# First attention: split keys and queries are laid out by transfers through DRAM, with 97-row scores and one bank for side products

**Profile.** One profiled execution on the slowest core, in us unless ns is written; L12 is line 12 of the kernel. 1 busy time (PEld: TensorE's weight loads), 2 busy tenths in 40 slices (PEclk: granted clock), 3 DMA queues, 4 the chain that ended last, 5 costly groups with the idle time before them and its releaser, 6 DMA issues.

```text
span 1011.9 us, 16254 instructions
## 1 busy us (share of the span) xinstructions
PE 928.4 (92%) x5784; PEld 762.8 (75%) x5784; DVE 616.1 (61%) x1378; ACT 514.7 (51%) x1268; POOL 484.7 (48%) x509
## 2 busy tenths in 40 slices
PE   6999989889998999989899899899998989989798
PEld 4676767789895678956589688799975679856698
DVE  2666768541778857689631466333778847798540
ACT  3666666654664326643455343664663327632662
POOL 2644657365453424545458144084543325455373
PEclk8999999999999999999999999899999999999999
DMA  9100000000362003310000200020460004200000
GB/s 346 41 1 2 2 1 1 1 2 1 125 218 85 1 1 125 126 63 1 1 21 1 84 2 1 3 92 22 151 255 1 1 22 146 84 1 1 1 11 32
DMA packets 15027, 52.49 MB, mean 52 GB/s; under 512 B 1507, under 2 KB 4067, under 8 KB 13796
## 3 DMA queue, kind: packets, MB, share of 16 engines
q1 hardware_dynamic: 14948, 51.46, 14.7%
HBM read 50.41 MB, written 1.05 MB: 51 GB/s over the span
## 4 chain that ended last, share of the span: by engine, by line
PE 73%; DVE 15%; ACT 5%; issue 3%; POOL 2%; DMA 0%; SPq 0%; DVEq 0%; ACTq 0%; POOLq 0%
PE ps L895 7%; PE ps L919 6%; PE ps L822 5%; PE ps L824 5%; PE ps L862 5%; PE ps L851 4%; PE ps L730 4%; PE ps L717 3%; PE ps L649 3%; PE ps L650 3%; PE ps L651 3%; PE ps L692 3%; PE ps L630 3%; PE ps L631 3%; PE ps L632 3%
## 5 line engine op out<-in xcount | busy, mean ns | idle before, releaser
L895 PE MATMUL ps<-arena,hT 128*128 128x512 f32 x256 | 120.1, 613 | 19.8 <-ACT hT L1246 19.8
L919 PE MATMUL ps<-arena,pT_all 128*128 128x256 f32 x512 | 116.4, 380 | 7.3 <-ACT pT_all L1305 5.9
L493 POOL TENSOR_TENSOR arena<-arena,rinv 128x640 f32<-128x640 f32 x64 | 80.4, 1256 | 82.9 <-DVE rinv L1443 82.5
L518 POOL TENSOR_TENSOR prob<-prob,rinv 128x512 f32<-128x512 f32 x32 | 49.5, 1547 | 134.3 <-DVE rinv L1639 134.3
L919 PEld LDWEIGHTS ps<-arena,pT_all 128*128 128x128 f32 x512 | 94.8, 190 | 20.5 <-ACT pT_all L1305 6.8
L485 POOL TENSOR_TENSOR rstd<-var,neg_half 128x1 f32<-128x1 f32 (+1 forms) x56 | 35.4, 633 | 152.0 <-DVE var L1458 152.0
L895 PEld LDWEIGHTS ps<-arena,hT 128*128 128x128 f32 x256 | 48.5, 194 | 73.2 <-issue 48.1
L1312 ACT ACTIVATE prob<-prob 128x512 f32<-128x512 f32 x32 | 20.2, 630 | 162.5 <-DVE prob L1627 162.5
L1198 ACT ACTIVATE arena_r<-ps,cols 128x256 fp32r<-128x256 f32 x128 | 66.4, 519 | 60.2 <-PE ps L632 60.1
L537 POOL TENSOR_TENSOR arena_r<-arena,arena_r 128x512 fp32r<-128x512 f32 x64 | 83.8, 1331 | 13.2 <-ACT arena L1199 13.2
L461 POOL TENSOR_TENSOR vacc<-vacc,vpart 128x256 f32<-128x256 f32 x60 | 44.1, 734 | 89.9 <-ACT vpart L1281 89.6
(11 more groups left out here) (162 smaller groups left out, 2417.2 us busy)
## 6 DMA issues: line engine op xcount, KB each, us to landing
ring<-in_heads_dram SPq DMA_DIRECT2D x64, 512.5 KB, 3.4
w<-in_w_dram SPq DMA_DIRECT2D x8, 1024.0 KB, 7.4
x<-in_x_dram SPq DMA_DIRECT2D x1, 1024.0 KB, 10.2
lnb<-in_lnb_dram SPq DMA_DIRECT2D x4, 256.0 KB, 8.8
ring<-in_wp_dram SPq DMA_DIRECT2D x1, 1024.0 KB, 5.2
out_dram<-x SPq DMA_DIRECT2D x4, 256.0 KB, 2.2
arena<-in_kinT_dram SPq DMA_DIRECT2D x1, 960.0 KB, 7.8
brow<-in_brow_dram SPq DMA_DIRECT2D x1, 768.0 KB, 11.4
```

The source lines that it names most:

```text
L493: g.tensor_tensor(w, w, rinv[:, n % 2, 0:2].unsqueeze(2).broadcast_to([P, 2, KEYS0]), ALU.mult)\
L895: last = mm(ps[:, half, :], hT[:, k, d, 0:P], A[:, d, b // 2, cols_of, sl, :].rearrange("p r s k -> p r (s k)"), start=(d == 0), stop=(d = ...
L919: last = mm(ps[:, 6, 0:D], pT[:, k, c, :], VW[:, b, c, :], start=(c == 0), stop=(c == PAIRS - 1))
```

**Starting point.**

- three executions: 1010.99, 1011.54, 1011.92 us, median 1011.54 us
- span of the profiled execution: 1011.9 us
- busy: TensorE 928.4 us (92%), VectorE 616.1 us, ScalarE 514.7 us, GpSimd 484.7 us
- 40 to 80 us: TensorE busy 37.0 us, VectorE 26.4 us, ScalarE 26.1 us, GpSimd 18.6 us, granted clock 1.00
- 20 to 40 us: TensorE busy 18.0 us, granted clock 0.75
- 10 to 20 us: DMA share 1.02, 423 GB/s, granted clock 0.81
- load of the row biases (brow): 11.4 us from issue to landing
- load of x: 10.2 us from issue to landing
- store of an output tile: 2.2 us from issue to landing

**Computes.**

```python
h = concatenate([ctx (4,64,256), x (4,256,256)], axis=1)   # 320 keys
q = (x @ q_w + q_b).reshape(4, 256, 16, 16)                # 16 heads of 16
kv = (h @ kv_w + kv_b).reshape(4, 320, 16, 16, 2)
attn = einsum('bkhd,bnhd->bhkn', q, k) / 16
attn = softmax(where(mask, attn, -inf))                    # mask: 64 context keys
out = einsum('bhkn,bnhd->bkhd', attn, v) @ out_w + out_b + x
out = rmsnorm(out, postnorm_w)
x = gelu(out @ mlp_w1 + mlp_b1) @ mlp_w2 + mlp_b2 + x
```

**Change tried.** Keys and queries, still split, are stored to DRAM and loaded back into the rows that the scores need. K0 and Q0 hold half a batch (8 heads) each, twice. Query rows of the two heads of a pair stand in the same 96 rows, in two planes `e`: 16 rows of a head and 16 rows of zeros in each block of 32; keys have both heads in each block. Row 96 is the mask for the keys and one for the queries. A score is thus a product of 97 rows for each head. The spreading products, the mask product and ScalarE's copies are gone. The scale and the negation are put into the query weights. All four `base` and all three `values_of` of the first batch are done before the first step; later ones stand at steps 0, 2, 8, 10, 12 and 14 and use bank 7. The loads of the first head weights wait for the last score, as Q0 lies under their ring.

```diff
         def base0_out(t):
+            bank = 7 - t if t < 4 else 7
+            return ps[:, bank, 0:S] if t % 2 else ps[:, bank, 0:KEYS0]
...
+            def spread0(b, m):
+                q = 2 * b + m
+                for w, (spare, at) in enumerate(((spare_k, slice(0, KEYS0)), (spare_q, slice(KEYS0, KEYS0 + S)))):
+                    sp.wait_ge(hl_ready, 2 * q + w + 1)
+                    sp.dma_start(spare[b, m].rearrange("c p n -> p c n"), HL[:, m, :, at].bitcast(F32))\
+                        .then_inc(hl_out[w], 16)
+                if b >= 1:
+                    sp.wait_ge(s0_ps, 16 * (b - 1) + 8 * m + 8)
+                if q == 0:
+                    sp.wait_ge(mask_ready, 1)
+                    sp.wait_ge(consts_ready, 1)
+                sp.dma_start(K0[96:97, m, :, 0:C].bitcast(F32),
+                             mask0[96:97, b * C:(b + 1) * C].bitcast(F32).unsqueeze(1).broadcast_to([1, 4, C]))\
+                    .then_inc(in_k0[m], 16)
+                sp.wait_ge(hl_out[0], 16 * (q + 1))
+                for block, part in enumerate((0, 1, 0)):
+                    sp.dma_start(K0[32 * block:32 * block + 32, m, :, :].bitcast(F32),
+                                 spare_k[b, m, part].rearrange("(j q) n -> q j n", j=4)).then_inc(in_k0[m], 16)
+                sp.wait_ge(hl_out[1], 16 * (q + 1))
+                if q == 0:
+                    sp.wait_ge(q0_set, 1)
+                for block, part in enumerate((0, 0, 1)):
+                    for e in range(2):
+                        at = 32 * block + 16 * e
+                        sp.dma_start(Q0[at:at + 16, m, :, e, :].bitcast(F32),
+                                     spare_q[b, m, part].rearrange("(j e q) n -> e q j n", j=4, e=2)[e])\
+                            .then_inc(in_q0[m], 16)
+
+            spread0(0, 0)
+            spread0(0, 1)
             load_mlp(0)
+            for b in range(1, B):
+                spread0(b, 0)
+                spread0(b, 1)
+            sp.wait_ge(s0_ps, TILES * PAIRS)
             load_keys(0)
...
                 def scores(n):
                     b, r, u = step0(n)
-                    pair = b * PAIRS + r
-                    pe.wait_ge(kq_ready, 2 * pair + 2)
+                    m, j = r // 4, r % 4
+                    if n % 8 == 0:
+                        pe.wait_ge(in_k0[m], 64 * (b + 1))
+                        pe.wait_ge(in_q0[m], 96 * (b + 1))
+                    if n == 1:
+                        pe.wait_ge(v0_ready, 3)
                     if n >= 2:
                         pe.wait_ge(p0_ready, n - 1)
                     for e in range(2):
-                        at = slice(C * e, C * e + C)
-                        last = mm(ps[:, 2 * (n % 2) + e, 0:KEYS0], Q0[at, pair % 3, u * P:(u + 1) * P],
-                                  K0[at, pair % 3, :], start=True, stop=True)
+                        last = mm(ps[:, 2 * (n % 2) + e, 0:KEYS0], Q0[0:97, m, j, e, u * P:(u + 1) * P],
+                                  K0[0:97, m, j, :], start=True, stop=True)
                     last.then_inc(s0_ps, 1)
...
-                base(0)
-                base(1)
+                for t in range(4):
+                    base(t)
                 pe.wait_ge(in_vw0, 16)
-                values_of(0, 0)
-                values_of(0, 1)
+                for j in range(3):
+                    values_of(0, j)
                 pe.wait_ge(consts_ready, 1)
-                pe.wait_ge(mask_ready, 1)
-                pe.wait_ge(copies_ready, 1)
-                for n in range(4):
-                    spread(n)
                 for i in range(N + 4):
-                    step, b = i % 16, i // 16
                     if i < N:
                         scores(i)
-                    late = i == 1 or step in (9, 13) and b + 1 < B
-                    if i + 4 < N and not late:
-                        spread(i + 4)
...
                         values(i - 5)
...
+                    if i < N:
+                        aside(i % 16, i // 16)
...
             for i in range(N + 4):
                 step, b = i % 16, i // 16
-                late = i == 1 or step in (9, 13) and b + 1 < B
-                if i + 4 < N and not late:
-                    spread0(i + 4)
                 if i < N:
                     exp0(i)
...
+            v.memset(Q0[0:96, :, :, :, :].bitcast(F32), 0.0).then_inc(q0_set, 1)
+            dve.wait_ge(in_base, 32)
+            v.tensor_scalar(w0[:, 1, :, :], w0[:, 1, :, :], -1.0 / HD, None, ALU.mult).then_inc(w0_scaled, 1)
```

More of the change, by code:

```diff
@@ L65 @@
 _col("L0_k_b", DH)
-_col("row48", 1)
-_col("strip", 4)
 _col("L0_v_b", DH)
@@ L125, in build @@
         e16q = sb("e16q", [1, P])
-        e48_f = sb("e48_f", [P, P])
-        e48 = sb("e48", [P, P], F32R)
+        qb0 = sb("qb0", [P, DH])
         mask_i = sb("mask_i", [P, B * C], I32)
@@ L152, in build @@
         x0 = arena[:, 14336:16384].rearrange("p (t n) -> p t n", t=TILES)
-        copies_f = arena[:, 0:512].rearrange("p (w c n) -> p w c n", w=2, c=2)
         HL = sb("HL", [P, DH, 2, KEYS0 + S], F32R)
[L158 to L161, removed]
+        first_r = overlay("first_r", [P, 2 * 4 * KEYS0], F32R)
+        K0 = first_r[:, :].rearrange("p (m j n) -> p m j n", m=2, j=4)
         PN = H * C + H
@@ L176, in build @@
         bo = sb("bo", [1, 4, D])
+        first_q = overlay("first_q", [P, 2 * 4 * 2 * S], F32R)
+        Q0 = first_q[:, :].rearrange("p (m j e n) -> p m j e n", m=2, j=4, e=2)
         ring = sb("ring", [P, RING, WIDTH])
@@ L214, in build @@
         ps = ctx.enter_context(nc.psum_tensor("ps", [P, 8, 512], F32))
+        spare_k = nc.dram_tensor("spare_k", (B, 2, 2, P, KEYS0), F32).ap()
+        spare_q = nc.dram_tensor("spare_q", (B, 2, 2, P, S), F32).ap()
         in_vec = sem("in_vec")
@@ L240, in build @@
         p0_ready = sem("p0_ready")
-        kq_ps = sem("kq_ps")
+        hl_out = [sem(f"hl_out{i}") for i in range(2)]
+        in_k0 = [sem(f"in_k0_{i}") for i in range(2)]
+        in_q0 = [sem(f"in_q0_{i}") for i in range(2)]
+        q0_set = sem("q0_set")
+        w0_scaled = sem("w0_scaled")
         base_ps = sem("base_ps")
@@ L244, in build @@
         hl_ready = sem("hl_ready")
-        copies_ready = sem("copies_ready")
-        kq_ready = sem("kq_ready")
         v0_ps = sem("v0_ps")
@@ L343, in step0, with base0_out @@
             return quad // 4, 2 * (quad % 4) + s % 2, s // 2
-        def last_step0(pair):
-            return 4 * (pair // 2) + 2 + pair % 2
+        def base0_out(t):
+            bank = 7 - t if t < 4 else 7
+            return ps[:, bank, 0:S] if t % 2 else ps[:, bank, 0:KEYS0]
         def v0_out(b, j):
-            bank = 4 + j if b == 0 and j < 2 else 6
-            return ps[:, bank, 256:512]
+            if j < 2:
+                return ps[:, 7 if b else 3, 256 * j:256 * j + 256]
+            return ps[:, 7 if b else 2, 0:P]
         block = ctx.enter_context(nc.Block())
@@ L363, in _ @@
             sp.dma_start(cols[:, :], t["cols"]).then_inc(in_vec, 16)
-            sp.dma_start(copies_f, t["copies"]).then_inc(in_vec, 16)
             sp.dma_start(mask_i[:, :], t["mask_i"]).then_inc(in_vec, 16)
@@ L419, in _ @@
             g = nc.gpsimd
+            g.memset(K0[96:97, :, :, :].bitcast(F32), 0.0).then_inc(pool_set, 1)
+            g.memset(Q0[96:97, :, :, :, :].bitcast(F32), 1.0).then_inc(pool_set, 1)
+            pool.wait_ge(pool_set, 2)
             g.memset(ident[:, :], 0.0).then_inc(pool_set, 1)
@@ L422, in _ @@
             g.memset(e16q[:, :], 0.0).then_inc(pool_set, 1)
-            g.memset(e48_f[:, :], 0.0).then_inc(pool_set, 1)
             g.memset(V0, 0.0).then_inc(pool_set, 1)
-            pool.wait_ge(pool_set, 5)
+            pool.wait_ge(pool_set, 6)
             g.affine_select(out=ident[:, :], in_=ident[:, :], compare_op=ALU.not_equal, fill=1.0,
@@ L428, in _ @@
             g.memset(e16q[:, :].rearrange("p (q r) -> p q r", q=4)[:, :, HD:HD + 1], 1.0).then_inc(pool_set, 1)
-            g.memset(e48_f[0:1, :].rearrange("p (q r) -> p q r", q=2)[:, :, 48:49], 1.0).then_inc(pool_set, 1)
             g.memset(lnb[:, :, 1, D:D + 1], 1.0).then_inc(pool_set, 1)
@@ L437, in add_row @@
                 g.tensor_tensor(dst[:, n, :], x[:, n, :], brow[:, ROWS.index(name), :], ALU.add).then_inc(xb_ready, 1)
-            pool.wait_ge(in_vec, 80)
+            pool.wait_ge(in_vec, 64)
             def keys(a, heads):
@@ L659, in base @@
                     b, m, w = t // 4, t // 2 % 2, t % 2
-                    o = ps[:, 6, 256:512] if w else ps[:, 7, 0:KEYS0]
+                    if t == 1:
+                        pe.wait_ge(w0_scaled, 1)
                     for d in range(DH):
-                        last = mm(o, w0[:, w, d, m * P:(m + 1) * P], kinT[:, d, b, C * w:KEYS0],
+                        last = mm(base0_out(t), w0[:, w, d, m * P:(m + 1) * P], kinT[:, d, b, C * w:KEYS0],
                                   start=(d == 0), stop=(d == 1))
@@ L712, in turn @@
```

(113 more changed lines are left out.)

**Predicted.** The prediction took the first attention to be bound by TensorE, its chain stepping between TensorE groups. Sum: 1011.5 us, minus 20 us over 64 steps, plus 8 us for the later start, gives 999.5 us; range 987 to 1011.

**Effect.** The kernel now needs 2.3% less time.

The kernel takes 989.12 us (median of four executions, 988.65 to 991.83) against 1011.26 us before. The ratio is 0.9773, with a 95% interval of 0.9750 to 0.9796. The profiled execution has a span of 986.9 us, against 1011.9 us.

A forecast was written before the change was run, and what follows sets the result against it.

The forecast's parts named there:

- Faster, 999.5 us forecast, within 987 to 1011: Whole kernel: from 1011.5 to 999.5 us; chances 0.82 faster, 0.05 the same, 0.13 slower.
- the net gain of a step: First attention's 2.71 us step: 0.28 us net from products and scores, 0.32 us with vanished waits; 20 us over 64 steps.
- The spreading products free 0.47 us a step: TensorE's chain in the first attention: one spread a step leaves, 0.43 us for queries, 0.48 + 0.03 us for keys.
- The scores, one after the other, give back 0.19 us: First attention's score pairs: no longer in separate row halves, they take 0.53 us consecutively instead of 0.34 us together.
- Vanished waits give 0.04 us: First attention's steps: waits on ScalarE's copies vanish, some 0.04 us a step.
- The gain holds for 64 steps: First attention: 0.32 us a step over all 64 steps, 20 us; VectorE at 1.8 us stays below the new 2.4 us.
- First score at about 28 us, a cost of 8 us after 4 us come back: Start: store and reload delay first scores from 15.8 us; of 12 us, some 4 return through side products done meanwhile.
- Later trips hide: Stores and reloads after the first: each has eight steps, about 19 us, and should hide.

**Why the prediction was right in direction and range, and half the size.**

The main cause is that the step was set by TensorE's chain, and that two things left this chain: the spreading products, and TensorE's waits around the projections for the next batch. In a middle batch of 16 steps, which fell from 43.98 to 34.64 us, putting back products of the spreading's shapes alone adds 3.80 us, putting the projections back to their old places alone adds 3.64 us with no more TensorE work, and both together make 41.98 us. That leaves 2.0 of the 9.3 us open. The whole kernel with both put back, which keeps the later start, takes 0.9974 of the time before (0.9953 to 0.9995), so that of the gain of 2.3% about 0.3% is left. ScalarE's time for its copies is no cause: with the copies alone put back a batch took 34.63 us.

Point by point:

- **Faster, 999.5 us forecast, within 987 to 1011.** Measured 989.12 us, near the lower end. The forecast change was -12 us, the measured one -22.1 us. The step that failed is the net gain of a step: 0.32 us was forecast, and 9.34 / 16 = 0.58 us was measured in the middle batches. Its terms erred to both sides, as the next points show (one gain too large, a cost that did not show, one gain too small), so that the time still fell into the range is in part luck.
- **The spreading products free 0.47 us a step.** Their share of the chain before is 7.48 / 16 = 0.47 us, as read. But their own worth is smaller: put back alone they cost 3.80 / 16 = 0.24 us. Beside them the scores and the turns of the probabilities become shorter, from 0.40 to 0.34 us and from 0.64 to 0.57 us a step, so TensorE's busy time grew by only 4.16 / 16 = 0.26 us a step, and 0.02 us of that filled idle time. A group's time in the chain is not what its removal gives.
- **The scores, one after the other, give back 0.19 us.** Wrong. In the chain a pair costs 0.40 us instead of 0.35 us, and with the scores in row halves again, in the kernel after, a batch took 34.70 us instead of 34.64 us, as the turn behind the pair became longer by as much (0.70 us instead of 0.64). The 0.19 us subtracted two different things: 0.53 us is the time of two products of 320 columns from the start of the first to the end of the second, 0.34 us a pair's share of the chain. The chain's share of two such products one after the other was 0.48 us in the kernel before.
- **Vanished waits give 0.04 us.** This is the step that failed in its mechanism. The forecast counted the waits for the copies alone and gave the move of the projections to other steps and to one bank no term beyond the start. The chain before shows 1.8 us after each double projection in which TensorE has no values to multiply until VectorE has split keys and queries, twice a batch; TensorE itself sat idle for 2.3 us of a batch so. Putting that placement back costs 3.64 / 16 = 0.23 us a step.
- **The gain holds for 64 steps.** Not so. The last batch, which projects nothing for a next one, gained 1.1 us from its first to its last score. After the change TensorE is busy only 26.1 of these 32.8 us and waits 6.8 us for VectorE's copy of the turned probabilities (1.5 us before); VectorE has 28.7 us of work there, as before (28.9 us), the first sums of squares of the next stage among it. The forecast compared VectorE's mean time of a step with TensorE's, for a middle stretch alone.
- **First score at about 28 us, a cost of 8 us after 4 us come back.** The mechanism held and the size was near. The first score came at 24.6 us instead of 15.8 us. The store of the keys, issued at 13.0 us, landed at 18.3 us, 5.3 us later, where such stores take 2.6 us in the median: it arrived within 1 us of the row biases queued ahead of it, which took 11.0 us from their issue at 6.4 us. The nine reloads took 0.4 us each to issue and not 0.6 us, and the last landed at 24.5 us. The first batch then gained 3.8 us more than a middle one, near the 4 us forecast, so the start cost some 5 us. How much of the 3.8 us comes from side products done meanwhile and how much from the clock (0.86 of full speed granted in the first batch before, 0.89 after) no run separates.
- **Later trips hide.** Right: TensorE waited for a reload once, for the first one, 11.3 us.

That the last 2.0 us of a middle batch belong to the copy behind the late spreading products, to the place of the products and to the longer double projection (2.16 us instead of 1.94) is read from the chains alone and was not shown: a kernel with products, placement and a copy with waits in both directions in each step took 41.99 us a batch.

How VectorE stood in the way of the start shows here, in the timeline of the kernel after (start us, us, engine, operation):

```profile
7.06 4.36 POOL L462 MEMSET arena<- 128x5120 f32 x1
7.68 3.76 DVE L1399 TENSOR_SCALAR qb<-cols 128x2 f32<-128x2 f32 x1 [0.99 <-DMA bo<-in_bo_dram]
7.96 3.62 DVE L1403 CAST mask_f<-mask_i 128x256 f32<-128x256 int32 x1
13.00 0.39 SPq L400 DMA_DIRECT2D spare_k<-HL  x1
18.29 1.29 SPq L412 DMA_DIRECT2D first_r<-spare_k  x3
19.68 2.72 SPq L420 DMA_DIRECT2D first_q<-spare_q  x6
24.64 0.87 PE L730 MATMUL ps<-first_r,first_q 97*128 97x320 f32 x2 [11.31 <-DMA first_q<-spare_q]
```

The keys could be stored only at 13.0 us, as the query bias (L1399) and with it all of VectorE's work behind it stood until GpSimd's memset ended at 11.4 us. Since the store then waited behind the row biases until 18.3 us, what this delay itself cost is open; it was not tried.

**What to carry to other kernels.**

When a part leaves the chain of the busiest engine, ask what the engine would then wait for: here two parts were worth 0.24 and 0.23 us a step, though the first had stood in the chain with 0.47 us. Shortening a third, the scores, by 0.05 us gave nothing, because the group behind it on the same engine became longer by as much: read the chain's shares of groups that follow each other together. When a change also moves small side work to other places, follow the chain through one such place before and after; here the waits around such places, twice a batch, were worth about as much as all removed products. Look at the last batch by itself, since it has other work beside it and other limits.

**What was not expected of the hardware.**

- Two products of 97 rows and 320 columns, one behind the other, take hardly longer than two of 64 rows side by side: 0.29 to 0.51 us in the chain against 0.34 to 0.36 us, and a single one has 392 ns in the median against 410 ns. Where a pair follows the values, its two weight loads of 0.19 us each take 0.30 us together (from 68.63 us, say), and the second lies beside the first product (from 68.64 us). The Trainium skill, TensorE: Matmul & The Clock Gate, section "Step-by-step: what each phase is for", says that a weight load may be pulled ahead of running products when the row groups differ or when it goes to the background buffer; the overlap in this trace, with the same rows for both, agrees with the second case.
- While GpSimd filled 128 x 5120 elements (7.06 to 11.42 us), a VectorE operation on 128 x 2 elements took 3.76 us and ended at 11.44 us. A cast of 128 x 256 behind it, begun at 7.96 us, ended at 11.58 us, 3.62 us later; it took 0.28 us in the kernel before. The Trainium skill, SBUF — State Buffer, section "SBUF: two separate sides", says that VectorE in some of its modes and GpSimd hold a shared pair of ports by turns for a whole instruction; the trace agrees.
